# The state-space stage of a four-part layer in another order, with the carried output row inside the first chunk

**Trace summary.** The page is one execution under the profiler, slowest core; times in us unless marked ns, Lnnn a source line. Parts: engine busy times, 40 slices in busy tenths (PEclk is TensorE's granted clock), DMA queues, the critical chain, the costliest instruction groups (busy, mean ns, idle before and its releaser), DMA issues. The chain is left out here.

```text
span 1992.4 us, 27551 instructions
## 1 busy us (share of the span) xinstructions
PE 1797.6 (90%) x9912; PEld 1257.8 (63%) x9912; DVE 1256.9 (63%) x1339; ACT 1071.9 (54%) x1714; POOL 459.7 (23%) x324
## 2 busy tenths in 40 slices
PE   7978999999999987999977899889898988799998
PEld 5743334444444445888855677777777767688886
DVE  5869999999999973433447555555545555243443
ACT  4568888989988854322226633543553453242221
POOL 5652102001001104401124330131033033261110
PEclk9989999999999998999978878967966987799999
DMA  3772212214212104211123001000000100331110
GB/s 102 217 227 57 67 45 57 70 43 116 61 28 78 25 28 151 84 41 63 64 85 102 1 12 54 1 12 26 29 1 22 43 1 12 131 114 64 63 42 21
DMA packets 62217, 122.45 MB, mean 61 GB/s; under 512 B 10896, under 2 KB 11024, under 8 KB 61968
## 3 DMA queue, kind: packets, MB, share of 16 engines
q1 hardware_dynamic: 62096, 120.73, 20.0%
HBM read 93.19 MB, written 27.39 MB: 61 GB/s over the span
## 5 line engine op out<-in xcount | busy, mean ns | idle before, releaser
L691 DVE TENSOR_TENSOR at_sums<-at_sums,at_probs 128x2048 f32<-128x2048 f32 x224 | 540.5, 2413 | 23.6 <-ACT at_probs L657 1.8
L657 ACT ACTIVATE at_probs<-at_lg 128x1024 f32<-128x1024 f32 x431 | 419.6, 1038 | 53.0 <-PE at_lg L773 46.0
L773 PE MATMUL at_lg<-q_stack,k_stack 128*128 128x512 f32 x1024 | 306.6, 418 | 37.2 <-ACT at_probs L657 25.7
L773 PEld LDWEIGHTS at_lg<-q_stack,k_stack 128*128 128x128 f32 x1024 | 175.7, 190 | 212.7 <-ACT at_probs L657 145.9
L1136 PE MATMUL f_gu_ps<-f_u_hi,f_gu_hi 128*128 128x512 f32 x704 | 281.1, 399 | 7.0 <-ACT f_gu_hi L1014 4.1
L1136 PE MATMUL f_gu_ps<-f_u_lo,f_gu_hi 128*128 128x512 f32 x704 | 280.9, 399 | 0.0
L784 PE MATMUL at_pv<-at_probs,v_all 128*32 128x512 f32 x2048 | 246.0, 598 | 0.0
L1075 DVE SCALAR_TENSOR_TENSOR f_h<-f_gu_ps,f_scale,f_act_g 128x512 f32<-128x512 f32 x88 | 66.0, 750 | 205.1 <-ACT f_act_g L1023 204.9
L1023 ACT ACTIVATE f_act_g<-f_gu_ps,f_scale 128x512 f32<-128x512 f32 x88 | 60.5, 688 | 209.4 <-PE f_gu_ps L1136 209.4
L1136 PEld LDWEIGHTS f_gu_ps<-f_u_hi,f_gu_hi 128*128 128x128 f32 x704 | 134.1, 190 | 40.6 <-issue 6.0
L1136 PEld LDWEIGHTS f_gu_ps<-f_u_lo,f_gu_hi 128*128 128x128 f32 x704 | 134.1, 190 | 32.6
(11 more groups left out here) (225 smaller groups left out, 3124.2 us busy)
## 6 DMA issues: line engine op xcount, KB each, us to landing
q_stack<-qk_turned SPq DMA_DIRECT2D x64, 256.0 KB, 5.9
stage<-w_ffn SPq DMA_DIRECT2D x11, 768.0 KB, 7.8
f_stage<-w_ffn SPq DMA_DIRECT2D x11, 512.0 KB, 3.7
qk_turned<-qkv_rot_hi SPq DMA_DIRECT2D x4, 1280.0 KB, 5.0
qk_turned<-qkv_rot_lo SPq DMA_DIRECT2D x4, 1280.0 KB, 8.7
stage<-w_ffn SPq DMA_DIRECT2D x9, 512.0 KB, 3.6
qkv_x<-x SPq DMA_DIRECT2D x16, 256.0 KB, 4.5
k_stack<-qk_turned SPq DMA_DIRECT2D x16, 256.0 KB, 5.5
```

The source lines that it names most:

```text
L657: act.activation(wide, lg[:, low:high + 1, :].rearrange("p h t -> p (h t)"), ACT.Exp, scale=SCALE).then_inc(exp_done, 1)
L691: dve.tensor_tensor(acc[:, :], first, probs[:, k % RING, :], ALU.add).then_inc(added, 1)
L773: last = pe.matmul(lg[:, bank, :], k_stack[:, u % KV_HEADS, s * P:(s + 1) * P], q_stack[u % 2][:, 2 * half + h, :], start=True, stop=True)
```

**Starting point.**

| what | value |
|---|---|
| time, median of 3 runs | 1991.45 us (1991.39 to 1994.2) |
| the profiled execution | 1994.11 us, span 1992.4 us |
| granted TensorE clock, mean of the span | 0.917 |
| TensorE (PE) busy | 1797.6 us, 90% |
| VectorE (DVE), ScalarE (ACT), GpSimd (POOL) busy | 1256.9, 1071.9, 459.7 us |
| TensorE busy in the window 1178 to 1690 us, the state-space stage's last three blocks or so | 458.9 of 512 us |

**Reference program.**

```python
zxbcdt = jnp.einsum('bld,di->bli', hidden_states, W_in)      # gate, xBC, dt
xBC = silu(conv_b + sum_k xpad[:, k:k + l, :] * conv_w[:, k])
dt = softplus(dt + dt_bias);  dA = exp(dt * -exp(A_log))
def step(h, inp):
    h = h * dA_t[:, :, None, None] + (dt_t[:, :, None] * x_t)[..., None] * B_t[:, None, None, :]
    y = jnp.einsum('bhpn,bn->bhp', h, C_t)
y = ys + D_skip[None, None, :, None] * x
y = y * silu(gate)
y = y * rsqrt(mean(y * y) + EPS) * norm_w
out = jnp.einsum('bld,do->blo', y, W_out)
```

**Patch.** The carried output row of the block before (`("out", -1)`) leaves the place behind the first convolution tile and goes between the second and third segment sums of chunk 1, that is, into the loop step of chunk 0. The first gate half goes ahead of the first `rows`. The last gate half and the last `rows` go ahead of the second segment sum. `from_chunk` of chunk 0 is done in three pieces, between segment sums. `to_state` goes ahead of the output row, and on VectorE `next_state` and `scale_x` ahead of `y_low`. `turn_y`, `high_y` and `y_low` signal in halves. GpSimd makes the high spreads of the first three segment sums of a block, which ScalarE made. Normalizing the next block's input goes from the chunk loop into the convolutions. The queue of stores and loads follows: the carried row's store now comes first in a block.

```diff
     gates = [(0, 0), (1, 0), (0, 1), (1, 1), (2, 0), (2, 1), (3, 0), (3, 1)]
-    gates_before_last = gates.index((3, 0))
-    order = [("conv", 0), ("out", -1), ("conv", 1), ("gate", 0, 0), ("conv", 2), ("gate", 1, 0), ("conv", 3),
-             ("cb", 0), ("conv", 4), ("gate", 0, 1), ("conv", 5), ("gate", 1, 1), ("conv", 6), ("gate", 2, 0),
-             ("conv", 7), ("conv", 8), ("gate", 2, 1), ("gate", 3, 0), ("gate", 3, 1),
+    FIRST_SPREADS = 3
+    order = [("conv", 0), ("conv", 1), ("gate", 0, 0), ("conv", 2), ("gate", 1, 0), ("conv", 3), ("cb", 0),
+             ("conv", 4), ("gate", 0, 1), ("conv", 5), ("gate", 1, 1), ("conv", 6), ("gate", 2, 0),
+             ("conv", 7), ("conv", 8), ("gate", 2, 1), ("gate", 3, 0), ("gate", 3, 1), ("out", -1),
              ("out", 0), ("out", 1), None, ("turn", 0), ("out", 2)]
     at = {use: i for i, use in enumerate(order) if use}
...
-                def spread_low(b, q, p):
+                def spread_la(b, q, p):
 
                     pool.wait_ge(seg_done, J * PARTS * b + PARTS * q + p + PRIME)
+                    if q == 0 and p < FIRST_SPREADS:
+                        pool.tensor_tensor(
+                            spread[0][:, :, :], upto[:, :].unsqueeze(1).to_broadcast([P, PART, P]),
+                            la_hi[:, q, p * PART:(p + 1) * PART].bitcast(F32).unsqueeze(2).to_broadcast([P, PART, P]),
+                            ALU.mult).then_inc(first_spread, 1)
                     pool.tensor_tensor(
                         spread[1][:, :, :], upto[:, :].unsqueeze(1).to_broadcast([P, PART, P]),
                         la_lo[:, q, p * PART:(p + 1) * PART].bitcast(F32).unsqueeze(2).to_broadcast([P, PART, P]),
...
 
                 with pool.Fori(0, BLOCKS) as b:
                     pool.wait_ge(la_made, b + 1)
-                    spread_low(b, 0, 0)
-                    spread_low(b, 0, 1)
+                    spread_la(b, 0, 0)
+                    pool.wait_ge(veps_made, b + 1)
+                    pool.tensor_tensor(rstd[:, :], veps[:, :], neg_half[:, 0:J], ALU.pow).then_inc(rstd_made, 1)
+                    spread_la(b, 0, 1)
+                    spread_la(b, 0, 2)
+                    skip(b, 0)
+                    spread_la(b, 0, 3)
                     weigh_b(b, 0)
-                    spread_low(b, 0, 2)
-                    spread_low(b, 0, 3)
-                    skip(b, 0)
                     for q in range(J):
                         if q < J - 1:
-                            spread_low(b, q + 1, 0)
-                            spread_low(b, q + 1, 1)
-                            if q == 2:
-                                pool.wait_ge(veps_made, b + 1)
-                                pool.tensor_tensor(rstd[:, :], veps[:, :], neg_half[:, 0:J],
-                                                   ALU.pow).then_inc(rstd_made, 1)
-                            spread_low(b, q + 1, 2)
+                            spread_la(b, q + 1, 0)
+                            spread_la(b, q + 1, 1)
+                            spread_la(b, q + 1, 2)
                             weigh_b(b, q + 1)
-                            spread_low(b, q + 1, 3)
+                            spread_la(b, q + 1, 3)
                             skip(b, q + 1)
                         gate_rms(b, q)
...
                     c = J * b + q
                     act.wait_ge(squared, c + 1 + PRIME)
-                    act.wait_ge(y_turned, c + 1 + PRIME)
                     act.wait_ge(out_done, c + PRIME)
-                    act.activation(y_hi[:, :], inside[:, :], ACT.Copy).then_inc(yhi_made, 1)
+                    for half in range(2):
+                        cols = slice(half * 512, (half + 1) * 512)
+                        act.wait_ge(y_turned, 2 * c + half + 1 + PRIME)
+                        act.activation(y_hi[:, cols], inside[:, cols], ACT.Copy).then_inc(yhi_made, 1)
...
                              (fill, 7), (silu, 6), (store_tok, 6), (fill, 8), (silu, 7), (open_gate, (2, 1)),
-                             (store_tok, 7)]
+                             (silu, 8), (open_gate, (3, 0)), (store_tok, 7), (open_gate, (3, 1)), (store_tok, 8)]
                     for i, (step, n) in enumerate(steps):
                         if i >= 1 and pending and (pending[0] < first_out_piece or i % 4 == 1):
 
                             with act.If(b < 1):
                                 w_high(pending.pop(0))
                         step(b, n)
-                    spread_high(b, 0, 0)
-                    silu(b, 8)
+                    tail_decays(b)
                     seg_to_mix(b, 0, 0)
-                    spread_high(b, 0, 1)
-                    tail_decays(b)
-                    store_tok(b, 8)
                     seg_to_mix(b, 0, 1)
-                    spread_high(b, 0, 2)
+                    growth(b, 0)
                     seg_to_mix(b, 0, 2)
                     spread_high(b, 0, 3)
-                    growth(b, 0)
                     seg_to_mix(b, 0, 3)
-                    open_gate(b, (3, 0))
-                    open_gate(b, (3, 1))
                     for q in range(J - 1):
                         spread_high(b, q + 1, 0)
+                        seg_to_mix(b, q + 1, 0)
                         spread_high(b, q + 1, 1)
-                        seg_to_mix(b, q + 1, 0)
+                        seg_to_mix(b, q + 1, 1)
                         spread_high(b, q + 1, 2)
-                        seg_to_mix(b, q + 1, 1)
                         square_y(b, q)
+                        seg_to_mix(b, q + 1, 2)
                         spread_high(b, q + 1, 3)
-                        seg_to_mix(b, q + 1, 2)
                         high_y(b, q)
                         growth(b, q + 1)
                         seg_to_mix(b, q + 1, 3)
...
                 def y_low(b, q):
-                    dve.wait_ge(yhi_made, J * b + q + 1 + PRIME)
-                    dve.tensor_tensor(y_lo[:, :], inside[:, :], y_hi[:, :].bitcast(F32),
-                                      ALU.subtract).then_inc(y_split, 1)
+                    for half in range(2):
+                        cols = slice(half * 512, (half + 1) * 512)
+                        dve.wait_ge(yhi_made, 2 * (J * b + q) + half + 1 + PRIME)
+                        dve.tensor_tensor(y_lo[:, cols], inside[:, cols], y_hi[:, cols].bitcast(F32),
+                                          ALU.subtract).then_inc(y_split, 1)
...
                     dve.wait_ge(across_done, c + 1 + PRIME)
+                    dve.wait_ge(inside_done, c + 1 + PRIME)
                     dve.wait_ge(skip_made, c + 1 + PRIME)
                     dve.tensor_tensor(y[:, q, :], y[:, q, :], inside[:, :], ALU.add).then_inc(inside_read, 1)
                     dve.wait_ge(inside_read, c + 1 + PRIME)
-                    dve.wait_ge(gate_made, 2 * J * b + (gates_before_last if q < J - 1 else 2 * J) + PRIME)
+                    dve.wait_ge(gate_made, 2 * J * (b + 1) + PRIME)
                     dve.tensor_tensor(y[:, q, :], y[:, q, :], gate[:, q, :], ALU.mult).then_inc(gated, 1)
...
                 with dve.Fori(0, BLOCKS) as b:
                     convolve(b, 0)
-                    with dve.If(b > 0):
-                        add_out(b - 1, J - 1)
                     convolve(b, 1)
                     log_terms(b)
                     convolve(b, 2)
                     time_steps(b)
                     convolve(b, 3)
                     mask_cb(b)
-                    for n in range(4, CONV_TILES):
-                        convolve(b, n)
+                    convolve(b, 4)
+                    normalize(b + 1)
+                    convolve(b, 5)
+                    convolve(b, 6)
+                    apply_norm(b + 1)
+                    convolve(b, 7)
+                    convolve(b, 8)
+                    scale_x(b, 0)
                     weigh_mix(b, 0, 0)
-                    scale_x(b, 0)
                     weigh_mix(b, 0, 1)
                     weigh_mix(b, 0, 2)
                     weigh_c(b, 0)
                     weigh_mix(b, 0, 3)
-                    for q in range(J):
-                        if q < J - 1:
-                            weigh_mix(b, q + 1, 0)
+                    for q in range(J - 1):
+                        weigh_mix(b, q + 1, 0)
                         gated_y(b, q)
-                        if q < J - 1:
-                            weigh_mix(b, q + 1, 1)
-                            weigh_mix(b, q + 1, 2)
-                            gate_eps(b, q)
-                            y_low(b, q)
-                            next_state(b, q)
-                            scale_x(b, q + 1)
-                            weigh_c(b, q + 1)
-                            weigh_mix(b, q + 1, 3)
-                        else:
-                            next_state(b, q)
-                            with dve.If(b < BLOCKS - 1):
-                                low_u(b + 1)
-                            gate_eps(b, q)
```

(145 more changed lines are left out.)

**Effect.** Faster: a run takes 3.5% less time than it did.

| | before | after |
|---|---|---|
| time, median | 1991.65 us (1991.39 to 1994.2) | 1924.16 us (1918.8 to 1926.12) |
| ratio, 95% interval | | 0.9654, 0.9632 to 0.9676 |
| the profiled execution | 1994.11 us | 1918.8 us |
| its span and mean granted clock | 1992.4 us, 0.917 | 1916.7 us, 0.945 |

A forecast was written before the change was run, and what follows sets the result against it. TensorE was taken to set the pace, busy nine tenths of the time over the four blocks. Terms of -29 - 4 + 9 + 6 = -18 us, and -10 us for the clock, gave 1963 us, range 1940 to 1986 us.

The forecast's parts named there:

- two waits of TensorE in the 12 passages: Chunk loop: waits for GpSimd's low spread and the scaled input, about 29 us over four blocks, nearly all to go.
- the idle terms: TensorE's waits: -29 us in chunk passages, -4 us for ScalarE's high spread, +9 us at the heads of three blocks.
- the clock's: Chunk passages: fewer gaps shorten the low-clock stretches, -10 us, under a microsecond for each of 12 passages.
- the gap at the head of a block: TensorE waits until ScalarE has made the rows of B and C: 4.1 us idle, +9 us in three blocks.
- running partly at half clock: Carried row moves into a stretch at clock 0.50: at most 5.6 us more per block, a third taken, +6 us.

**Why the prediction was right in direction and wrong in size.**

The main cause of the measured outcome: TensorE no longer stands still in the later passages from one chunk of 128 tokens to the next (two in each block of four chunks, eight in the state-space stage), and so its granted clock stays near 2.4 GHz there, at 0.95 in place of 0.70 in the block that was read closest. In the stage the gain was 76.7 us in the two profiled executions, of which 21.6 us were idle time and 55.1 us the same 3752 matmuls run faster; the mean granted clock of the stage went from 0.81 to 0.88. Of the 55.1 us, 50.1 us lie in those eight passages. With one gap of 2.04 us put back in each of the eight and the order of work kept, the kernel took 1983.65 us in place of 1924.16, nearly the 1991.65 of before.

Point by point:

- The kernel was forecast to get faster, to 1963 us, because two waits of TensorE in the 12 passages would go: one for GpSimd's low spread of the log decays, one for the scaled input `dtx`. They went: before they came to 16.8 and 12.9 us, and after the change the passages have neither. The net of the idle terms, forecast as -24 us, was measured as -21.6 us in the stage. That they agree so well is partly luck: GpSimd's two spreads in the first chunk brought a new wait of 2.4 us in each of the four blocks, the waits of `rows` for ScalarE's silu rose from 6.0 to 13.0 us, and against these 8.6 us of idle time ahead of segment sums went that no term had counted.
- The step that failed is the clock's: the term was mis-sized. The prediction gave -10 us to shorter half-clock stretches, under a microsecond for each of 12 passages. TensorE's busy time fell by 55.1 us in the stage, and by 50.1 us in eight passages, some 6.3 us each. The trace of before held the sign of it: a stretch of 11 us at a clock of 0.50 (1150 to 1161 us) stood close behind two gaps, of 1.70 and 1.07 us, shown below. The prediction had the direction, that fewer gaps shorten such stretches, but put a size to it that no reading bore: half of those 11 us, 5.5 us in one passage, was there to be won. Eight gaps of 2.04 us, 16.3 us by their own length, made the kernel 59.5 us slower.

```profile
1143.90 0.47 PE L2038 MATMUL ss_seg<-ss_spread_hi,ss_beyond_r 128*128 128x512 f32 x1 [1.70 <-POOL ss_spread_lo L1489]
...
1145.68 5.21 PE L2097 MATMUL ss_inside<-ss_dtx,ss_work 128*128 128x64 f32 x32 [1.07 <-DVE ss_dtx L1829]
```

- By the mean clocks, the stage spent about 2 x (1 - 0.81) x 685.7 = 261 us at half clock before and 2 x (1 - 0.88) x 609.0 = 146 us after; half of the difference is 57 us, beside the 55.1 us measured in busy time. The Trainium skill, "TensorE: Matmul & The Clock Gate", section "Part 1: The HAM clock gate", says that the slow state is the default and that activity releases it; by its section "HAM oscillation" half of the time spent throttled is the price. The trace agrees with the price, 57 against 55.1 us, and fits the first: the clock was 0.50 in the 11 us behind the gaps before the change, and 0.95 in the passages that have none after it.
- The split of the turned y in halves had no term in the prediction. Its worth was hidden: in the kernel before `from_chunk` waited for the scaled input, which came still later. With the state update early alone, a wait of 0.9 to 1.1 us for the low part of y came out in all 12 passages and the kernel took 1954.12 us; with y in halves as well it took 1904.39 us. The changed kernel with y whole again took 1974.2 us. Both parts are needed, since in most passages the clock falls behind whichever gap is left.
- The output row carried in from the block before, now inside the first chunk, was forecast to cost 15 us: 9 for the gap at the head of a block that it had filled, 6 for running partly at half clock. Both readings were close for themselves: the gap is 3.78 us where 4.1 was read ahead, and one such row takes 7.48 us (1279.65 to 1287.13 us) in place of 5.6. But as a decision the row's place is neutral: with the row alone put back, the kernel took 1918.39 us, with ratios to before that overlap (0.961 to 0.9662 against 0.9632 to 0.9676).
- What the change has beyond the early state update and the halves of y does not pay: with these two alone the kernel took 1904.39 us, ratio 0.9563 (0.9539 to 0.9587), below the whole change. In the whole change each block has a wait of 2.42 us for GpSimd's double spread, 9.7 us in all where the two parts alone have 0.7 us of waits for the low spread, and the last three blocks have one of 3.8 to 3.9 us for the first rows, which was 1.1 us before. Which of the other parts costs the 20 us was not tried singly, except the row.

**What to carry to other kernels.**

Where TensorE sets the pace, sort its waits by what stands around them: waits of 1 to 2 us in a run of small matmuls cost about four times their own length here, through the clock (by the medians, 59.5 us for 16.3 us of gaps put in ahead of the last segment sum, 50.0 us for some 11 us more of waits for y put whole again). Look at every gap of such a run: with one of 0.9 to 1.1 us left in each passage the kernel took 1954.12 us, and 1904.39 us once most of those were closed too. And look for the wait behind the wait, because the one that ends last in the trace hides the next.

**What the runs showed of the hardware that was not expected.**

- Behind a gap of 2.04 us ahead of the small matmuls of a passage the granted clock fell from 2.4 to 1.2 GHz: `from_chunk` took 5.87 us in place of 3.68 and `from_state` 4.07 in place of 2.35, and the clock over the 15.3 us behind the gap was 0.55. Gaps of 0.8 to 1.4 us in all passages did the same in most of them (clock of the stage 0.82 with y whole, 0.88 with y in halves).

```profile
1491.49:1506.80 15.31, 15.26 (x106) 13.00 (x107) 6.76 (x7) 5.83 (x16) 7.32 (x6) 0.55 0.10 35
```

- A gap of the same length elsewhere did nothing to the clock. In the kernel before, TensorE stood for 1.94 us ahead of a segment sum at the head of a block, with runs of projections of 512 columns before and behind it, and the clock behind it was 1.00. So the length of a gap alone does not tell what it costs. The gap in the timeline and the clock around it:

```profile
1277.69 0.48 PE L2038 MATMUL ss_seg<-ss_spread_hi,ss_beyond_r 128*128 128x512 f32 x1 [1.94 <-issue]
```

```profile
1277.20:1283.00 5.80, 5.02 (x24) 3.93 (x25) 0.69 (x1) 4.19 (x11) 2.25 (x3) 1.00 0.01 3
```

- A passage without gaps can still lose the clock for a short time. With the early state update and the halves of y alone, TensorE went through `from_chunk` and `from_state` of one passage at 1.00 with 0.05 us idle, and the clock was at 0.52 in the 3.5 us that followed, with no gap between. Why such a dip comes in some of these passages and not in others stays open.

```profile
1156.70:1163.00 6.30, 6.25 (x67) 5.74 (x65) 5.94 (x14) 3.68 (x11) 2.70 (x3) 1.00 0.11 43
1163.30:1166.80 3.50, 3.50 (x38) 2.43 (x38) 3.47 (x4) 2.12 (x6) 3.50 (x3) 0.52 0.19 67
```

- A gap of 3.8 us ahead of the first rows, between full matmuls of 512 columns, did less harm: the clock over the 8 us around it, 1204.4 to 1212.4 us, was 0.79, and 3.7 us behind the gap the matmuls were back at 0.40 us from 0.63.

```profile
1204.40:1212.40 8.00, 4.22 (x14) 3.38 (x14) 3.36 (x9) 7.84 (x13) 0.00 (x0) 0.79 0.12 46
```
